# Opening of a four-layer graph network: edge constant by a product, pair 1's features in two parts, another order of the first weights

### What is the reference?

```python
def layer0(X, A, Wv, bv, aw, ab, Wk, bk):          # 3 hops, transition weights from edges
    Xw = X @ Wv + bv
    sj = Xw @ aw[:d, 0]
    si = Xw @ aw[d:, 0]
    e = leaky_relu(sj[:, None, :] + si[:, :, None] + ab[0], 0.2)
    alpha = A * exp(e)
    transition = alpha / (sum(alpha, axis=-1, keepdims=True) + 1e-12)
    H, Xk = 0, X
    for k in range(3):
        H = H + Xk @ Wk[k] + bk[k]
        Xk = transition @ Xk
    return relu(H)

x = layernorm(x + layer0(x, adj, ...))
x = layernorm(x + layer1(x, adj, ...))             # 3 GCN steps
x = layernorm(x + layer2(x, adj, ...))             # attention masked by adj
x = layernorm(x + layer3(x, adj, ...))             # softmax gate over nodes times x @ Wv.T
```

### What does the change do?

- The constant: `aw` and `bv` are loaded as 8 rows of 128, VectorE multiplies and sums them by row, a ninth row holds `ab`, and a product of nine rows of ones spreads the sum over the partitions in PSUM. TensorE issues it behind chunk 2 of hop 1, and ScalarE copies it out ahead of the high parts of hop 2.
- GpSimd computes nothing ahead of its low parts of hop 1 and of chunk 0 of hop 2; the sum of the hop biases comes behind them, on 4 rows.
- The features of pair 1 are split in two parts: chunk 0, then chunks 1 to 3.
- The weights are loaded as hop 1, hop 2, edge, where hop 1 and edge took turns before hop 2.
- VectorE makes the low parts of hop 2 (chunks 1 to 3) ahead of the edge vectors, and the wait for the edge vectors moves from the first half of hop 2 to its second.
- `aw` stands in banks 6 and 7. The hop bias is spread by four DMAs, later in the queue. In layer 3 the first broadcast of weights moves into the middle of the product after it.

```diff
...
@@ -83,8 +83,9 @@
         q2T = sb("q2T", [P, 2, C, 2 * P])
 
         rw_partial = sb("rw_partial", [P, D])
-        hop_row = sb("hop_row", [1, 3, D])
-        edge_bias_row = sb("edge_bias_row", [1, D + LINE])
+        hop_row = sb("hop_row", [C, 3, P])
+        edge_vectors = sb("edge_vectors", [2 * C, 2, P])
+        edge_products = sb("edge_products", [2 * C, P])
         edge_raw = sb("edge_raw", [P, C, LINE // C])[:, :, 0:EDGE_COLS]
         qk3_raw = sb("qk3_raw", [P, C, P])
 
@@ -149,7 +150,7 @@
         part_cols = slice(0, LEAD), slice(LEAD, D + EDGE_COLS)
         y2_ps, s_ps = bank01[:, BANK - LEAD:BANK - LEAD + D], y2_parts[1][:, D - LEAD:]
         hop1_ps, hop0_ps = [bank[2], bank[3], bank[6]], bank[4:6]
-        aw_ps = bank[0:2]
+        aw_ps, edge_const_ps = bank[6:8], bank[0][:, 0:1]
         edge_bc_ps, trans0T_ps = bank[7][:, 0:N], bank[7][:, BANK - P:BANK]
 
         agg_ps, step_ps, setup_ps = [bank[6], bank[0]], [bank[1], bank[7], bank[2]], [bank[3], bank[5]]
...
@@ -312,23 +313,30 @@
             load_xT(1)
             for c in range(1, C):
                 load_chunk(HOP0, c)
-            for c in range(C):
-                load_chunk(HOP1, c)
-                load_chunk(EDGE, c)
+            sp.dma_start(edge_vectors[:, 0, :], aw0.rearrange("(q n) b -> q (n b)", n=P)).then_inc(s["rows_loaded"], 16)
+            for a in range(2):
+                sp.dma_start(edge_vectors[a * C:(a + 1) * C, 1, :], bv0.rearrange("(q n) -> q n", n=P)) \
+                    .then_inc(s["rows_loaded"], 16)
+            sp.dma_start(sums[2 * C:2 * C + 1, 1:2], ab0.rearrange("(a n) -> a n", a=1)).then_inc(s["rows_loaded"], 16)
+            load(HOP1)
             load(HOP2)
+            load(EDGE)
+            sp.dma_start(hop_row[:], bk0.rearrange("k (q n) -> q k n", n=P)).then_inc(s["hop_row_loaded"], 16)
             load_xT(2)
             sp.dma_start(adj_nat[:], adj).then_inc(s["adj_loaded"], 16)
             load_xT(3)
             load_x(0)
             wait_split(sp, HOP0)
             load(GCN1)
-            sp.wait_ge(s["pool_rows"], HOP_BIAS_ROW)
-            sp.dma_start(bias_hop[:], hop_row[0:1, 0:1, :].broadcast_to([1, P, D])).then_inc(s["hop_bias_loaded"], 16)
             load_xT(4)
             load_x(1)
             sp.wait_ge(s["pool_const"], 3)
             for g in HALVES:
                 sp.dma_start(adjT[g, :, g], adj_turned[g]).then_inc(s["adjT_loaded"], 16)
+            sp.wait_ge(s["pool_rows"], HOP_BIAS_ROW)
+            for q in range(C):
+                sp.dma_start(bias_hop[:, q * P:(q + 1) * P], hop_row[q:q + 1, 0:1, :].broadcast_to([1, P, P])) \
+                    .then_inc(s["hop_bias_loaded"], 16)
             load_xT(5)
             wait_split(sp, HOP1)
             wait_split(sp, HOP2)
@@ -402,16 +410,12 @@
                 ins.then_inc(s["pool_rows"], 1)
                 pool.wait_ge(s["pool_rows"], pool_rows[0])
 
-            product = rw_partial[0:1, :]
-            pool.wait_ge(s["aw_loaded"], 16)
-            link(nc.gpsimd.tensor_tensor(product, edge_rows[0:1, 0:D], edge_rows[0:1, D:], ALU.add))
-            pool.wait_ge(s["rows_loaded"], 16 * 3)
-            link(nc.gpsimd.tensor_tensor(product, product, edge_bias_row[0:1, 0:D], ALU.mult))
-            link(nc.gpsimd.tensor_tensor(hop_row[0:1, 0, :], hop_row[0:1, 0, :], hop_row[0:1, 1, :], ALU.add))
-            link(nc.gpsimd.tensor_tensor(hop_row[0:1, 0, :], hop_row[0:1, 0, :], hop_row[0:1, 2, :], ALU.add))
             for c in range(C):
                 low_chunk(HOP1, c)
             low_chunk(HOP2, 0)
+            pool.wait_ge(s["hop_row_loaded"], 16)
+            link(nc.gpsimd.tensor_tensor(hop_row[:, 0, :], hop_row[:, 0, :], hop_row[:, 1, :], ALU.add))
+            link(nc.gpsimd.tensor_tensor(hop_row[:, 0, :], hop_row[:, 0, :], hop_row[:, 2, :], ALU.add))
 
             for p in range(PAIRS):
                 if p < PAIRS - 2:
@@ -486,6 +490,12 @@
                     mm(aw_ps[a], first_row[:], edge_rows[:, a * D:(a + 1) * D], start=True, stop=True) \
                         .then_inc(s["rows_mm"], 1)
 
+            def broadcast_edge_const():
+                pe.wait_ge(s["edge_sums"], 1)
+                pe.wait_ge(s["rows_loaded"], 16 * 4)
+                rows = slice(0, 2 * C + 1)
+                mm(edge_const_ps, ones[rows, :], sums[rows, 1:2], start=True, stop=True).then_inc(s["rows_mm"], 1)
+
             def wait_x0T(p):
                 pe.wait_ge(s["x0T_hi"], p + 1)
                 pe.wait_ge(s["x0T_lo"], p + 1)
@@ -495,7 +505,9 @@
                 for c in range(C):
                     wait_split(pe, HOP0, c)
                     for p in range(2):
-                        if c == 0:
+                        if p == 1 and c == 0:
+                            pe.wait_ge(s["x0T_lead"], 2)
+                        elif c == p:
                             wait_x0T(p)
                         rows_chunk(hop0_ps[p], p, w_hop0, c, stop=False)
 
@@ -504,11 +516,16 @@
                     wait_split(pe, HOP1, c)
                     for p in range(2):
                         rows_chunk(hop1_ps[p], p, w_hop1, c, stop=False)
+                    if c == HALF:
+                        broadcast_edge_const()
 
             def hop2_part(p, part):
 
-                if p == 0 and part == 0:
-                    pe.wait_ge(s["edge_weights"], 1)
+                if p == 0:
+                    if part == 0:
+                        pe.wait_ge(s["const_out"], 1)
+                    else:
+                        pe.wait_ge(s["edge_weights"], 1)
                 elif part == 0:
                     wait_x0T(p)
                     pe.wait_ge(s["y2_lo"], y2_count(p - 1, 0))
@@ -811,9 +828,8 @@
             mix_values(PAIRS - 2)
             turn3(2)
             mix_values(PAIRS - 1)
-            broadcast_w3(0)
             for p in range(PAIRS - 4):
-                first3(p)
+                first3(p, before_chunk=lambda c: broadcast_w3(0) if p == 0 and c == HALF else None)
                 neighbours(p + 1)
                 turn3(p + 3)
                 rest3(p + 2)
@@ -887,30 +903,17 @@
             def agg_high(k):
                 high(feat(k, H), chunks(agg_ps[k % 2]), s["agg_mm"], k + 1, s["feat_hi"])
 
-            def load_row(dst, b, loaded):
-                act.dma_start(dst, b.rearrange("(a n) -> a n", a=1)).then_inc(loaded, 16)
-
-            load_row(edge_bias_row[0:1, 0:D], bv0, s["rows_loaded"])
             act.wait_ge(s["tables"], 2)
             act.dma_start(edge_rows[0:1, :], aw0.rearrange("n b -> b n")).then_inc(s["aw_loaded"], 16)
-            load_row(edge_bias_row[0:1, D:D + 1], ab0, s["rows_loaded"])
-            act.dma_start(hop_row[:], bk0.rearrange("(o k) n -> o k n", o=1)).then_inc(s["rows_loaded"], 16)
             x0T_high(0)
             high_chunk(HOP0, 0)
-            x0T_high(1)
+            high(feat(1, H)[:, 0:1], xT_raw[:, 1, 0:1], s_xT_loaded[1], 16, s["x0T_lead"])
+            high(feat(1, H)[:, 1:], xT_raw[:, 1, 1:], s_xT_loaded[1], 16, s["x0T_hi"])
             for c in range(1, C):
                 high_chunk(HOP0, c)
             for c in range(C):
                 high_chunk(HOP1, c)
-                if c == HALF - 1:
-                    act.wait_ge(s["pool_rows"], EDGE_PRODUCT_ROW)
-                    product = rw_partial[0:1, :]
-                    nc.scalar.activation(product, product, ACT.Copy, accum_out=sums[0:1, 1:2]).then_inc(s["edge_sums"], 1)
-                    act.wait_ge(s["edge_sums"], 1)
-                    nc.scalar.activation(sums[0:1, 3:4], sums[0:1, 1:2], ACT.Identity,
-                                         bias=edge_bias_row[0:1, D:D + 1]).then_inc(s["edge_sums"], 1)
-                    act.wait_ge(s["edge_sums"], 2)
-                    act.dma_start(edge_const, sums[0:1, 3:4].unsqueeze(1).broadcast_to([1, P, 1])).then_inc(s["edge_const_loaded"], 16)
+            high(edge_const, edge_const_ps, s["rows_mm"], 3, s["const_out"])
             for c in range(C):
                 high_chunk(HOP2, c)
             x0T_high(2)
@@ -1177,7 +1180,7 @@
 
                 dve.wait_ge(s["hop2_mm"], y2_count(p))
                 ve.tensor_scalar(diag[:, p, :], node_ident[:], s_ps[:, 0:1], None, ALU.mult).then_inc(s["diag0"], 1)
-                dve.wait_ge(s["edge_const_loaded"], 16)
+                dve.wait_ge(s["const_out"], 1)
                 ve.tensor_tensor(edge_i[p], s_ps[:, 1:2], edge_const, ALU.add).then_inc(s["edge_i"], 1)
 
             def transition_sum(p):
@@ -1210,7 +1213,7 @@
 
             def hop_bias(p):
                 dve.wait_ge(s["hop_mm"], p + 1)
-                dve.wait_ge(s["hop_bias_loaded"], 16)
+                dve.wait_ge(s["hop_bias_loaded"], 16 * C)
                 ve.tensor_tensor(hop0_ps[p % 2], hop0_ps[p % 2], bias_hop[:], ALU.add).then_inc(s["hop_bias"], 1)
 
             def hop_sum(p):
...
@@ -1275,17 +1278,22 @@
             x0T_low(0)
             low_chunk(HOP0, 0)
 
-            x0T_low(1)
```

(20 more changed lines are left out.)

### What does the profiler show before the change?

The page is one execution under the profiler, slowest core; times in us unless marked ns, Lnnn a source line. Parts: engine busy times, 40 slices in busy tenths (PEclk is TensorE's granted clock), DMA queues, the critical chain, the costliest instruction groups (busy, mean ns, idle before and its releaser), DMA issues.

```text
span 295.9 us, 4747 instructions; the slowest of 8 cores (295.0 to 295.9 us)
## 1 busy us (share of the span) xinstructions
PE 284.8 (96%) x1678; PEld 251.3 (85%) x1678; DVE 193.4 (65%) x547; ACT 134.4 (45%) x289; POOL 91.0 (31%) x97
## 2 busy tenths in 40 slices
PE   8599999999999999999999999999999999999991
PEld 6389888888888888888888888898989898899991
DVE  5894777668677654766761343774658687777664
ACT  3651413333334636544432247456355645366573
POOL 5850021022121249744810036440104040311102
PEclk9999999999999999999999999999999999999997
DMA  7999998600400500413441000000000000001122
GB/s 157 324 329 162 208 160 197 209 2 27 116 0 2 142 3 0 142 39 106 143 101 43 0 0 2 0 3 0 0 2 0 3 0 2 0 0 38 72 74 106
DMA packets 14336, 21.57 MB, mean 73 GB/s; under 512 B 3557, under 2 KB 4325, under 8 KB 14312
## 3 DMA queue, kind: packets, MB, share of 16 engines
q1 hardware_dynamic: 14016, 21.14, 26.7%
q10 hardware_dynamic: 296, 0.11, 0.2%
HBM read 18.89 MB, written 2.10 MB: 71 GB/s over the span
## 4 chain that ended last, share of the span: by engine, by line
PE 93%; DVE 2%; DMA 2%; ACT 1%; issue 1%; SPq 0%
PE bank L462 61%; PE bank L677 8%; PE bank L576 7%; PE bank L477 5%; PE bank L652 4%; PE bank L456 2%; PE bank L699 2%; DMA xT_raw<-in_xT_dram 2%; DVE w_hop_k L1131 1%; PE bank L750 1%; PE bank L541 1%; DVE featT L1131 1%; DVE xs L1411 0%; PE bank L745 0%; ACT xs L857 0%
## 5 line engine op out<-in xcount | busy, mean ns | idle before, releaser
L462 PE MATMUL bank<-w_hop_q_v_qk,featT 128*128 128x320 f32 (+1 forms) x288 | 57.3, 345 | 0.0
L462 PEld LDWEIGHTS bank<-w_hop_q_v_qk,featT 128*128 128x128 f32 x288 | 45.4, 188 | 3.7
L462 PE MATMUL bank<-w_hop_edge_gcn,featT 128*128 128x256 f32 (+2 forms) x288 | 48.0, 321 | 0.0
L394 POOL TENSOR_TENSOR cols<-cols 128x1 f32<-128x1 f32 x32 | 18.0, 563 | 95.9 <-DVE cols L1151 89.9
L462 PE MATMUL bank<-w_gcn_v,featT 128*128 128x512 f32 x192 | 47.4, 396 | 0.0
L462 PEld LDWEIGHTS bank<-w_hop_edge_gcn,featT 128*128 128x128 f32 x288 | 41.6, 190 | 3.8
L462 PEld LDWEIGHTS bank<-w_gcn_v,featT 128*128 128x128 f32 x192 | 35.1, 188 | 6.8
L1131 DVE TENSOR_TENSOR featT<-bank,featT 128x512 fp32r<-128x512 f32 x32 | 22.0, 687 | 28.5 <-ACT featT L840 28.3
L840 ACT ACTIVATE nodes<-bank 128x512 fp32r<-128x512 f32 (+1 forms) x25 | 14.5, 579 | 44.3 <-DVE cols L1181 17.0
L857 ACT ACTIVATE xs<-xs,cols 128x512 f32<-128x512 f32 (+1 forms) x32 | 25.1, 800 | 19.5 <-DVE cols L1156 19.5
L462 PE MATMUL bank<-w_hop_k,featT 128*128 128x512 f32 x96 | 24.2, 397 | 3.1 <-DVE featT L1131 2.3
(11 more groups left out here) (138 smaller groups left out, 438.2 us busy)
## 6 DMA issues: line engine op xcount, KB each, us to landing
raw<-in_L_gnn_Wk_dram SPq DMA_DIRECT2D x12, 256.0 KB, 7.5
raw<-in_L_gnn_W_dram SPq DMA_DIRECT2D x12, 256.0 KB, 5.4
xT_raw<-in_xT_dram SPq DMA_DIRECT2D x8, 256.0 KB, 8.8
xs<-in_x_dram SPq DMA_DIRECT2D x8, 256.0 KB, 8.8
out_dram<-xs SPq DMA_DIRECT2D x7, 256.0 KB, 2.0
raw<-in_L_gnn_Wv_dram SPq DMA_DIRECT2D x4, 256.0 KB, 7.0
raw<-in_L_gnn_Wq_w_dram SPq DMA_DIRECT2D x4, 256.0 KB, 4.5
raw<-in_L_gnn_Wk_w_dram SPq DMA_DIRECT2D x4, 256.0 KB, 4.2
```

Of the source, the lines that this page charges most:

```text
L394: nc.gpsimd.tensor_tensor(rstd[layer][p], var_eps[layer][p], minus_half, ALU.pow) \
L462: last = mm(dst, featT[:, f % IN_FLIGHT, a, c, :], w[:, b, c, cols], start=c == 0 and i == 0, stop=stop and c == C - 1 and i == 2)
```

### How fast was the old version?

| | |
|---|---|
| median of 3 runs | 298.91 us |
| profiled execution, own time | 297.7 us |
| its span (slowest core) | 295.9 us |
| busy: TensorE, VectorE, ScalarE, GpSimd | 96%, 65%, 45%, 31% |
| granted TensorE clock over 0 to 40 us | 1.00 |
| TensorE in the chain that ended last | 93% |
| longest TensorE waits, in all | 2.3 us (L462, VectorE's features of pair 1), 1.1 us (start), 0.8 us (L462, hop-0 lows), 0.4 us (L750, the weight broadcast of layer 3) |

### What was expected?

TensorE was taken to bound the kernel, in the opening too. 298.9 us plus a 5.6 us stall minus 0.4 for layer 3 gave 304.1; 1.1 for a slow restart made 305.2 us, range 302.7 to 308.0.

### What happened to the run time?

New time over old: 1.0254, so slower.

The changed kernel takes 306.16 us (median of three executions, 305.60 to 306.69), 1.0254 times the kernel before, interval 1.0202 to 1.0306. It is slower.

A forecast was written before the change was run, and what follows sets the result against it.

The forecast's parts named there:

- The chain of waits: Hop 2, pair 0: highs wait for the constant until 18.8 us, lows end near 22.6, edge columns ready near 28.8.
- The loss at that point: Second half of hop 2, pair 0: TensorE idles waiting for the edge columns, plus 5.6 us.
- The clock: After the idle time in hop 2: TensorE may restart slowly, costing up to 2 us, counted as 1.1.
- Layer 3: The moved first broadcast of weights in layer 3 gives back at most 0.4 us.
- The gains of the opening: Opening: hop 0 ends near 14.6 us instead of 16.3, hop 1 near 20.3 instead of 21.9.
- the wait of 0.75 us behind pair 1's first products: Opening, TensorE: this wait shrinks; no size given.
- The other way to a faster kernel: Edge reductions shorten without GpSimd, TensorE restarts at once: stall some 4 us, end near 302.8 us; within 2% had 0.41.

The follow-up runs named there:

- the last two experiments: The changed kernel with the four hop-bias DMAs issued early, plus 20 zero products in TensorE's idle time (304.20 us) or both orders undone (299.46 us).

### Why was the prediction right, and where its sizes were off?

The forecast was 305.2 us, in a range of 302.7 to 308.0, slower by over 2% as the likeliest outcome (0.56); measured were 306.16 us, a ratio of 1.0254. The mechanism was the forecast one, and parts of the sum were off in ways that cancelled.

**The main cause.** On core 4 TensorE stood idle for 5.5 us between the two halves of hop 2 of pair 0 (the first two graphs), waiting for the edge columns, and then ran for some 4 us at a granted clock of 0.50, that is at 1.2 GHz. The edge columns came late because VectorE made its hop-2 lows (the low parts of the hop-2 weights) first, 3.08 us from 19.42 on, as ScalarE's high parts had waited for the constant until 18.2 us. Then it made the eight reductions for the edge vectors (22.4 to 28.2 us), where in the kernel before they ran under hop 1, by 19.6 us. The second half of hop 2 began at 28.7 us. With the order of the loads and of VectorE put back, and the hop bias issued early, the kernel took 299.46 us against 299.90 before: a ratio of 0.9996 (0.9969 to 1.0023). So the two orders and the late hop bias are enough to explain the loss, within the interval.

**The chain of waits** was forecast link by link, and two of its sizes were off in opposite ways. The product for the constant was put at 18.8 us; it ran at 17.91 us on core 2, from whose rows the forecast was made, and at 17.76 on core 4. The opening had gained more than forecast. The lows behind it took longer than forecast, 3.08 us, where the same three had taken 1.89 before, so that the reductions began at 22.43 us on core 4 (forecast 22.6) and the second half at 28.68 (forecast 28.8). That these two times came within 0.2 us is in part luck. What made the forecast possible was to follow each engine's own order of statements: a wait in ScalarE's program for a product that TensorE issues behind three chunks of hop 1 holds all of ScalarE's work behind it.

**The loss at that point** was put at 5.6 us, by the rows of core 2 of the kernel before, and on core 2 it is 5.6 us: the second half began at 21.74 plus a third of 4.48, that is 23.23, and now begins at 28.83. On core 4 it is 6.3 us, from 22.4 (20.91 plus a third of 4.48) to 28.68. The rows of hop 2 on core 4 before and on core 2 after:

```profile
20.91 4.48 PE L462 MATMUL bank<-w_hop_edge_gcn,featT 128*128 128x256 f32 x36
```

```profile
28.83 5.51 PE L466 MATMUL bank<-w_hop_edge_gcn,featT 128*128 128x258 f32 x24 [5.49 <-DVE w_hop_edge_gcn L1295]
```

**The clock** was the term that was sized too small: counted as 1.1 us, weighted by its chance, of a possible 2. On core 4 hop 1 of pair 2 begins 6.48 us after the start of the second half (28.68 to 35.16 us), before it was 4.49 us: 2.0 us more. Over the cores it is 1.5 to 2.9 us, the most on cores 2 and 5. The granted clock was 0.50 from 28 us to 32 us, and had fallen while TensorE did nothing: the mean of 24 to 28 us is 0.75. The Trainium skill says in "TensorE: Matmul & The Clock Gate", section "Why this matters for your kernels", that idle gaps between bursts of matmuls send TensorE back to its lower clock; the trace agrees, as 5.5 us of idle time did it. Shorter waits went both ways here. One of 2.3 us on core 2 of the kernel before had left the granted clock at 1.00. With the orders of the loads and of VectorE put back, waits of 2.3 and 2.1 us for the hop bias on cores 5 and 6 were followed by 0.50, and 12 products took 4.50 us instead of 2.91. What sets them apart stays open. That the clock counts for the time was tested: with 20 small products in the idle time the clock stayed at 1.00, and with the hop bias early as well the kernel fell to a ratio of 1.0138 (1.0105 to 1.0171). With the products alone it stayed at 1.0257 (1.0197 to 1.0316), since TensorE reached the next wait, 1.6 us for the hop bias.

**Layer 3**, where the first broadcast of weights moved into the product after it, was to give back at most 0.4 us. On core 4 the later neighbours' product begins 7.76 us later than before (260.35 to 268.11), and the transposes of the probabilities just ahead of the moved broadcast 8.38 us later (253.71 to 262.09): 0.6 us came back there. In sum, on core 4: 6.3 + 2.0 - 0.6 = 7.7 us, against 302.8 - 295.3 = 7.5 us of span. The rows of that product, before and after:

```profile
260.35 0.33 PE L745 MATMUL bank<-k,adjT 128*128 128x64 f32 x2
```

```profile
268.11 0.33 PE L762 MATMUL bank<-k,adjT 128*128 128x64 f32 x2
```

**The gains of the opening** were forecast rightly in direction and were real. Hop 1 was to begin at 14.6 us and end at 20.3; on core 2 it began at 13.74 instead of 16.30 and ended at 19.9 instead of 21.9, and on core 4 it ended at 19.7 instead of 21.1. One part was wrong: the wait of 0.75 us behind pair 1's first products was to shrink, and on core 2 it is 1.00 us now. The gain was not lost in the change, since the constant's product stands in hop 1 and the whole chain of waits hangs on it; without the gain the second half of hop 2 would, by that chain, have begun later still. It did not shorten the kernel, because TensorE then waited 5.5 us for the edge columns, more than it had gained. With both orders put back, the high parts of hop 2 again began only when the constant was out, at 18.5 us, and TensorE waited for them in the first half of hop 2.

That pair 1's low took 1.51 us before and 0.98 us in two parts fits what the Trainium skill says in "SBUF — State Buffer", section "SBUF: two separate sides", of the port pair that VectorE and GpSimd share and that one of the two holds for a whole instruction. That operation was also split, but the hop-2 lows, the same three in every kernel, show the effect alone: they took 1.89 us with GpSimd idle (in the kernel before, and with VectorE's order put back), 3.08 us beside its work in the change, and 4.31 us with the constant's copy moved behind the highs, where GpSimd was busy nearly all that time. The other way to a faster kernel that the prediction named, shorter reductions without GpSimd beside them, did not come: a reduction took 0.69 us before and after.

**What was missed.** The prediction did not speak of the hop bias. Its four DMAs are issued behind the fifth load of features, which waits for VectorE; in the change their lateness is hidden behind the 5.5 us. With both orders put back TensorE waited up to 2.3 us for it (core 5), with the idle time filled up to 1.9 us. With both orders put back and the bias left late the kernel took 302.13 us (1.0102), with the bias early 299.46 (0.9996).

**What stays open.** How the 7.5 us divide between the constant's place, VectorE's order and the loads' order has no single answer. The constant's copy moved behind the highs gave 2.7 us, VectorE's order put back alone 1.5 us, the orders of VectorE and of the loads 4.0 us; the steps share one chain and do not add. The loads' order put back alone was not run. Nor was the moved constant together with the restored orders, which would show whether the 1.3 to 2 us that the opening gained can be kept.

### What carries over to other kernels?

- When work of an engine is put ahead of other work, ask who waits for the second: here two in-order programs were tied together by one small copy, and the product that freed it stood behind three quarters of a stage. A gain in a stage counts only if the next stage's inputs come earlier too.
- An idle time of TensorE can be paid twice, by itself and by the low clock after it (5.5 us and 2.0 us here on core 4; 2.3 us and 1.6 us in one experiment). Read the granted clock behind every long wait.
- When an experiment takes away a cause and the time does not move, read its waits before dropping the cause: here a second wait of 1.6 us had come up in its place.
- Read more than one core. With the constant's copy moved, the gain missed its forecast on core 5 because its weights landed late, and on most other cores because GpSimd worked beside VectorE.

### What was not expected of the hardware?

- The same transfer landed at very different times on the eight cores of one execution. With the constant's copy behind the highs, the first hop-2 chunk let ScalarE begin at 13.78 us on core 2 and at 16.86 on core 5. With VectorE's order put back, the first edge chunk let VectorE begin at 16.88 us on core 6 and at 19.93 on core 3.
- In the last two experiments the granted clock was for a time neither of its two levels, on all eight cores. Stretches of the one with both orders undone and the hop bias early, core 7:

```profile
14.00:16.00 2.00, 2.00 (x10) 1.69 (x9) 1.87 (x5) 0.63 (x1) 0.68 (x2) 1.00 1.04 287
...
20.00:24.00 4.00, 3.36 (x15) 2.52 (x16) 2.62 (x3) 2.85 (x6) 2.92 (x3) 0.81 0.99 358
...
32.00:36.00 4.00, 3.93 (x24) 3.21 (x24) 2.87 (x11) 2.03 (x5) 0.00 (x0) 1.00 0.70 65
```

The clock fell from 1.00 to 0.81 while TensorE was busy, and was back at 1.00 from 32 us on (from 26 us on cores 0 to 3). The Trainium skill tells in "TensorE: Matmul & The Clock Gate", section "Seeing it yourself", of a limit by peak current at 13/16 of the clock once three cores of a die run dense matmuls, held while the load lasts. The 0.81 agrees with the 13/16. The end does not: the clock came back while TensorE stayed as busy as before, and here the measurement decides. It may be why the kernel before took 299.90 us on this chip, at a mean granted clock of 0.986, and 298.87 us on the other, at 0.994, and a kernel that idles in that stretch would lose less by it; neither was tested.
